# Null key's score in the last score column, and leaky spiking steps rewritten with one select-and-subtract instruction each

**Trace summary.** How to read it: one execution, slowest core, us unless ns; L and a number is a source line. 1 busy time by engine, 2 the same in 40 slices (tenths; PEclk the granted TensorE clock), 3 DMA queues, 4 the chain that set the end, 5 groups by cost and what they waited for, 6 DMA issues and landing times.

```text
span 1706.3 us, 40915 instructions
## 1 busy us (share of the span) xinstructions
PE 1442.9 (85%) x13614; PEld 1209.3 (71%) x13615; DVE 1303.1 (76%) x2393; ACT 911.1 (53%) x1960; POOL 922.1 (54%) x900
## 2 busy tenths in 40 slices
PE   1698999998869888767999999996899639999994
PEld 1577777777658777755888888874778527888883
DVE  3598989898864989998888888875888498444457
ACT  1455665555636555443555555553777426544444
POOL 1677777777744545433343443434887212777733
PEclk9799999999998989887999999997999669999997
DMA  6300000000002000000000000001000313222245
GB/s 182 78 6 5 5 5 5 5 5 5 4 7 71 0 0 0 0 1 24 7 6 5 6 6 5 6 7 41 16 13 14 121 41 96 90 95 94 92 145 178
DMA packets 89490, 63.64 MB, mean 37 GB/s; under 512 B 50766, under 2 KB 84305, under 8 KB 89426
## 3 DMA queue, kind: packets, MB, share of 16 engines
q1 hardware_dynamic: 82514, 44.98, 9.6%
q0 software_dynamic: 6912, 17.84, 3.4%
HBM read 39.18 MB, written 18.35 MB: 34 GB/s over the span
## 4 chain that ended last, share of the span: by engine, by line
PE 45%; DVE 20%; issue 15%; POOL 11%; ACT 5%; DMA 1%; SPq 1%; DVEq 1%; POOLq 0%; ACTq 0%
PE psQ L1987 7%; PE psW L1738 6%; PE psQ L1691 6%; PE psW L1969 4%; POOL masked_bias L645 4%; PE psS L1707 3%; POOL rq L659 3%; DVE mem L1315 2%; POOL qn L662 2%; DVE spk L1320 2%; PE psS L1753 2%; DVE mem L1317 2%; PE psT L1716 2%; DVE ex L1176 2%; PE psT L1668 2%
## 5 line engine op out<-in xcount | busy, mean ns | idle before, releaser
L632 POOL TENSOR_TENSOR pn<-ex,rden 128x1024 f32<-128x1024 f32 x64 | 122.0, 1906 | 325.2 <-DVE rden L1204 325.2
L1738 PE MATMUL psW<-wout,oT 128*128 128x256 f32 x1536 | 209.1, 289 | 22.4 <-ACT oT L845 19.6
L1738 PEld LDWEIGHTS psW<-wout,oT 128*128 128x128 f32 x1536 | 190.7, 191 | 37.6 <-ACT oT L845 18.3
L1691 PE MATMUL psQ<-wq,xT 128*128 128x512 f32 x768 | 203.5, 417 | 0.0
L839 ACT ACTIVATE ex<-ex 128x1040 f32<-128x1040 f32 x64 | 68.6, 1072 | 197.5 <-DVE ex L1176 197.5
L1987 PE MATMUL psQ<-W,exT 128*128 (+1 forms) x624 | 172.6, 412 | 0.1
L682 POOL TENSOR_TENSOR hT<-hf,hT 128x512 fp32r<-128x512 f32 x64 | 105.2, 1647 | 121.6 <-ACT hT L913 121.6
L1691 PEld LDWEIGHTS psQ<-wq,xT 128*128 128x128 f32 x768 | 149.5, 202 | 30.2
L645 POOL TENSOR_TENSOR masked_bias<-bias_t,negmask 128x1024 f32<-128x1024 f32 x64 | 140.1, 2189 | 0.2
L1707 PE MATMUL psS<-pT,vv 64*64 64x256 f32 x1024 | 124.4, 382 | 6.7 <-ACT pT L823 6.7
L1987 PEld LDWEIGHTS psQ<-W,exT 128*128 128x128 f32 x624 | 110.9, 191 | 19.4 <-issue 0.4
(11 more groups left out here) (288 smaller groups left out, 3739.2 us busy)
## 6 DMA issues: line engine op xcount, KB each, us to landing
both<-results SPq DMA_DIRECT2D x16, 512.0 KB, 8.6
raw_w<-W SPq DMA_DIRECT2D x27, 256.0 KB, 4.7
vv<-vp SPq DMA_DIRECT2D x256, 16.0 KB, 1.8
xf<-xf_all SPq DMA_DIRECT2D x4, 1024.0 KB
out<-X SPq DMA_DIRECT2D x8, 512.0 KB, 2.9
X<-x SPq DMA_DIRECT2D x1, 3584.0 KB, 16.0
raw_q<-Wq SPq DMA_DIRECT2D x2, 1024.0 KB, 6.4
bvv<-v_all SPq DMA_DIRECT2D x128, 16.0 KB, 1.8
```

Source lines behind the costliest of these rows:

```text
L632: nc.gpsimd.tensor_tensor(pn[:], ex[:, :, 0:S], rden[:].unsqueeze(2).to_broadcast([P, H, S]), ALU.mult).then_inc(sem("t_pn"), 1)
L1691: mm = nc.tensor.matmul(psQ[:, half, :], xT[u][:, k, :], wq[w][:, k, half * 512:half * 512 + 512], start=(k == 0 and j == 0), stop=(k == K ...
L1738: mm = nc.tensor.matmul(psW[:, 0:D], oT[u][:, c, :], wout[w][:, c, :], start=(u == 0 and c == 0 and w == 0), stop=(u == 1 and c == CH - 1))
```

**Timings so far.**

| what | value |
|---|---|
| time, median of 3 runs (lowest, highest) | 1705.47 us (1703.48, 1706.47) |
| profiled execution: its time, its span | 1708.24 us, 1706.3 us |
| busy over the span: TensorE, VectorE, ScalarE, GpSimd | 85%, 76%, 53%, 54% |
| 800 to 1060 us (layer 1 attention): TensorE busy | 258.62 of 260 us, granted clock 0.99 |
| 66 to 360 us (layer 0 attention): TensorE, VectorE, GpSimd busy | 261.31, 262.09, 228.84 of 294 us, clock 0.98 |
| 660 to 690 us (one feed-forward group): TensorE, VectorE busy | 26.14, 27.11 of 30 us, clock 0.90 |
| start of the first spiking step of two successive groups | 666.81 and 697.49 us |
| ScalarE's half of `cT` in the group between them | 683.74 us, 1.02 us long |
| start of TensorE's `psW` L1738 of two successive tiles, layer 1 | 949.99 and 961.90 us |

**Task.**

```python
# attention, layers 0 and 1 (layer 0 has l2-normalised q and k)
sim = einsum('bhid,bjd->bhij', q, k) * scale        # j: null key + 64 keys
sim = sim + attn_bias                               # null column: one bias per head
sim = where(causal, neg, sim); sim = where(m, sim, neg)
attn = softmax(sim, axis=-1)
out = einsum('bhij,bjd->bhid', attn, v)
...
# feed-forward of layer 0
h = square(relu(einsum('bsd,fd->bsf', x, W_fc)))
y = einsum('bsf,df->bsd', h, W_proj)
def step(mem, _):
    reset = spike_fn(mem - THRESHOLD)               # u > 0
    mem_new = BETA * mem + y - reset * THRESHOLD    # 0.9, 1.0
    spk = spike_fn(mem_new - THRESHOLD)
    return (mem_new, spk)
_, spks = scan(step, zeros_like(y), None, length=5)
return sum(spks, axis=0) / 5
```

**Modification.** In attention, the null key's score goes into column 64 of `ex` (in layer 0 by the addition of its bias that was there already, in layer 1 by a new copy of 16 elements). The maximum and the subtraction then run over 65 columns instead of 64; the separate maximum (`mm16`) and the separate subtraction of the null column are gone. In the spiking part the state is kept as (threshold reset minus leaky sum) with changing sign, so that reset and subtraction are one `scalar_tensor_tensor`, and the count another: 13 instructions a group (1 `tensor_scalar`, 12 `scalar_tensor_tensor`) for 17.

```diff
+FIRES = 3 * LIF_STEPS - 2
...
-                        reach(pool, sem("t_snr"), 2 * t - 2)
+                        reach(pool, sem("t_snr"), t - 1)
...
-                reach(act, sem("f_lif"), 13 * g)
+                reach(act, sem("f_lif"), FIRES * g)
...
-                            dve.wait_ge(sem("t_snr"), 2 * t + 1)
-                            nc.vector.tensor_tensor(sn[par][:], sn[par][:], nbias[:], ALU.add).then_inc(sem("t_snr"), 1)
-                            dve.wait_ge(sem("t_snr"), 2 * t + 2)
+                            dve.wait_ge(sem("t_snr"), t + 1)
+                            nc.vector.tensor_tensor(ex[:, :, S], sn[par][:], nbias[:], ALU.add).then_inc(sem("t_null"), 1)
+                        else:
+                            nc.vector.tensor_copy(ex[:, :, S], sn[par][:]).then_inc(sem("t_null"), 1)
+                        dve.wait_ge(sem("t_null"), done + t + 1)
                         dve.wait_ge(sem("t_left"), done + t + 1)
-                        nc.vector.tensor_reduce(m16[:], keys, AX.X, ALU.max).then_inc(sem("t_m0"), 1)
+                        nc.vector.tensor_reduce(m16[:], ex[:], AX.X, ALU.max).then_inc(sem("t_m0"), 1)
                         dve.wait_ge(sem("t_m0"), done + t + 1)
-                        nc.vector.tensor_tensor(mm16[:], m16[:], sn[par][:], ALU.max).then_inc(sem("t_m1"), 1)
-                        dve.wait_ge(sem("t_m1"), done + t + 1)
-                        nc.vector.tensor_tensor(keys, keys, mm16[:].unsqueeze(2).to_broadcast([P, H, S]), ALU.subtract)
-                        nc.vector.tensor_tensor(ex[:, :, S], sn[par][:], mm16[:], ALU.subtract).then_inc(sem("t_sub"), 1)
+                        nc.vector.tensor_tensor(ex[:], ex[:], m16[:].unsqueeze(2).to_broadcast([P, H, S + 1]),
+                                                ALU.subtract).then_inc(sem("t_sub"), 1)
...
             def fire(g, n):
                 done = sem("f_lif")
-                reach(dve, done, 13 * g + n)
+                reach(dve, done, FIRES * g + n)
                 if n == 0:
                     dve.wait_ge(sem("f_y"), g + 1)
-                    reach(dve, sem("f_count"), 4 * g)
-                kind, k = (2, 0) if n == 0 else ((n - 1) % 3, (n - 1) // 3 + 1)
-                if kind == 2 and k >= 2:
-                    dve.wait_ge(sem("f_count"), 4 * g + k - 1)
-                if kind == 0:
-                    src = cur if k == 1 else mem
-                    ins = nc.vector.scalar_tensor_tensor(mem[:], src[:], LIF_BETA, cur[:], ALU.mult, ALU.add)
-                elif kind == 1:
-                    ins = nc.vector.tensor_tensor(mem[:], mem[:], spk[(k + 1) % 2][:], ALU.subtract)
+                    reach(dve, sem("f_x1"), g)
+                    ins = nc.vector.tensor_scalar(count[:], cur[:], LIF_THRESHOLD, None, ALU.is_gt)
+                elif n % 3 == 0:
+                    ins = nc.vector.scalar_tensor_tensor(count[:], minus[:], -LIF_THRESHOLD, count[:], ALU.is_lt, ALU.add)
+                elif n == 1:
+                    ins = nc.vector.scalar_tensor_tensor(step[:], cur[:], LIF_BETA, cur[:], ALU.mult, ALU.add)
+                elif n == 2:
+                    ins = nc.vector.scalar_tensor_tensor(minus[:], cur[:], LIF_THRESHOLD, step[:], ALU.is_gt, ALU.subtract)
+                elif n % 3 == 1:
+                    ins = nc.vector.scalar_tensor_tensor(step[:], minus[:], LIF_BETA, cur[:], ALU.mult, ALU.subtract)
                 else:
-                    src = cur if n == 0 else mem
-                    ins = nc.vector.tensor_scalar(spk[k % 2][:], src[:], LIF_THRESHOLD, None, ALU.is_gt)
+                    ins = nc.vector.scalar_tensor_tensor(minus[:], minus[:], -LIF_THRESHOLD, step[:], ALU.is_lt, ALU.add)
                 ins.then_inc(done, 1)
-                if kind == 2 and k > 0:
-                    dve.wait_ge(done, 13 * g + n + 1)
-                    if k == 1:
-                        reach(dve, sem("f_x1"), g)
-                        ins = nc.vector.tensor_tensor(count[:], spk[0][:], spk[1][:], ALU.add)
-                    else:
-                        dve.wait_ge(sem("f_count"), 4 * g + k - 1)
-                        ins = nc.vector.tensor_tensor(count[:], count[:], spk[k % 2][:], ALU.add)
-                    ins.then_inc(sem("f_count"), 1)
```

More of the change, by code:

```diff
@@ L254, in build @@
         m16 = sb("work", "m16", [P, H], F32)
-        mm16 = sb("work", "mm16", [P, H], F32)
         ex = sb("work", "ex", [P, H, S + 1], F32)
@@ L271, in build @@
         cur = sb("ffn_work", "cur", [P, G4 * D], F32)
-        mem = sb("ffn_work", "mem", [P, G4 * D], F32)
-        spk = [sb("ffn_work", f"spk{i}", [P, G4 * D], BF16) for i in range(2)]
+        step = sb("ffn_work", "step", [P, G4 * D], F32)
+        minus = sb("ffn_work", "minus", [P, G4 * D], F32)
         count = sb("ffn_work", "count", [P, G4 * D], BF16)
@@ L1295, in add_to_x @@
             def add_to_x(g):
-                dve.wait_ge(sem("f_count"), 4 * g + 4)
+                dve.wait_ge(sem("f_lif"), FIRES * g + FIRES)
                 rows = X[:, bass.ts(g, G4), :]
@@ L1342, in ffn @@
                         for n in (2 * f, 2 * f + 1):
-                            if n < 13:
+                            if n < FIRES:
                                 fire(g - 1, n)
@@ L1366, in last_group @@
             def last_group(i):
-                for n in {-1: range(0, 4), 0: range(4, 9), 1: range(9, 13)}.get(i, ()):
+                for n in {-1: range(0, 4), 0: range(4, 9), 1: range(9, FIRES)}.get(i, ()):
                     fire(GROUPS - 1, n)
```

**After the run.** Run time went down by 1.7%.

| | before | after |
|---|---|---|
| median of 8 runs | 1705.40 us | 1676.86 us |
| profiled execution: time, span | 1708.24, 1706.3 us | 1673.38, 1671.5 us |
| ratio after/before, 95% interval | | 0.9833, 0.9822 to 0.9844 |

The change takes 28.5 us off. The prediction was 1648 us, with a range from 1628 to 1668 us: the direction came true, half of the size did not.

A forecast was written before the change was run, and what follows sets the result against it. It took TensorE to bound layer 1's attention, VectorE's late cT the feed-forward groups, and steps held by GpSimd layer 0's attention. Savings of 39 + 7 + 11 = 57 us gave 1648 us, range 1628 to 1668.

The forecast's parts named there:

- 39 us from the feed-forward groups: Feed-forward part: TensorE's wait for cT and its slow products vanish, 6.6 us at each of six group boundaries, 39 us.
- 7 us from the passage into layer 1: Behind the last feed-forward group, where VectorE sets the start of layer 1: another 7 us come off.
- 11 us from layer 0's attention: Layer 0's attention: earlier sum and earlier end of GpSimd's qn save 0.35 us on each of 32 tiles, 11 us.
- fused spiking steps keep 1.22 us whatever GpSimd does: Feed-forward spiking part on VectorE: twelve steps of about 1.22 us and one of 0.69, unaffected by GpSimd.
- forecast moment of `cT`: Feed-forward group: VectorE's steps end near 684, so cT is there at 686.0 us, before TensorE is free at 686.5.
- 0.3 us to the earlier sum: Layer 0's attention: the hold passes to the next small VectorE step, so the sum starts only about 0.3 us earlier.
- 0.1 us to an earlier end of `qn`: Layer 0's attention: GpSimd's qn ends 0.1 us earlier in each tile.
- the hold was expected on `qmx`: Layer 0's attention: GpSimd's hold passes from the removed 16-element subtraction (1.88 us) to the next VectorE step, a small tensor_scalar.
- layer 1's attention gives little: Layer 1's attention: TensorE is busy 258.62 of 260 us, so what VectorE saves there is worth nothing.

**Why the prediction was wrong.**

The prediction said 1648 us from three terms: 39 us from the feed-forward groups, 7 us from the passage into layer 1, 11 us from layer 0's attention. The kernel came to 1676.86 us, 28.5 us less than before.

**The step that failed: fused spiking steps keep 1.22 us whatever GpSimd does.** This was read off one old instruction of the same kind, which averaged 1.215 us while the subtractions beside it averaged 1.88 us. The difference was not the kind but the place. GpSimd makes its subtraction `hT` eight times a group, and seven of these begin while a VectorE piece is running; that piece keeps its length, and the one that starts behind it is lengthened by 0.98 us. The old fused step was often the piece already running: one started at 673.34 us and took 1.21, `hT` began at 673.72, and the subtraction behind, from 674.59, took 2.20. In the new order the same instruction takes 2.20 us in one place of the group and 1.21 in another. Seven pieces of 0.98 us fell between the first spiking step and `cT` before the change, and seven still do: `cT` starts 22.45 us behind the first step, against 22.74 before. So TensorE's wait is 4.02 us instead of 4.33, its first product still takes 2.93 us (the granted clock is 0.50, the level of 1.2 GHz, behind the wait in both kernels), and a group is 30.45 us long instead of 30.7. The averages had counted the holds as the price of the removed instructions. The forecast moment of `cT`, too, took 2.35 us for the normalisation `c`, which is its held length; unheld it takes 1.38. By the unheld lengths the 17 old instructions come to 16.0 us (nine of 0.69, eight of 1.22) and the 13 new ones to 15.3: there was hardly anything to win. Put alone into the kernel before, the spiking part gave 5.4 us, of which the groups' 1.3 us are seen in the trace; the other 4 stay open.

The main cause of the miss is GpSimd's hold, and that is shown. With `hT`'s subtraction of 512 columns replaced by a power of 8 columns, which takes GpSimd no less time and holds nothing, the changed kernel ran at 1640.62 us, 36.2 us lower, the fused steps took 1.22 to 1.28 us on average, and between groups TensorE's wait was gone and the first product took 1.55 us at full granted clock. The same replacement in the kernel before gave 1664.43 us, 40.9 us less. A gain of that order exists, but it belongs to the hold and not to the form of the spiking steps: the two kernels without it are 23.8 us apart, which the attention part's 24.5 us explain. Even without the hold the forecast 39 us were too much for the groups: in the kernel before their eight `cT` then span 176.6 us instead of 206.0, 29.4 less, and the rest of the 40.9 comes behind the last `cT`. The replacement changed both the operation and its size; which of the two lifts the hold isn't separated.

The Trainium skill, "SBUF — State Buffer", "Who interferes with whom", says that a VectorE instruction with two SBUF inputs contends with a GpSimd instruction that reads SBUF, and that the order of issue decides who blocks. By that rule the fused steps, with two SBUF inputs each, are exposed like the subtractions, and the trace agrees: the step that started before `hT` kept its 1.21 us, the one behind it took 2.20. It doesn't agree for every GpSimd instruction that reads SBUF: beside the power `rq`, which also reads SBUF, steps with two SBUF inputs took 0.17 and 0.19 us.

**Right, but sized too small: layer 0's attention.** The main cause of the 28.5 us is here. Put alone, the attention part gave 24.5 us (1681.68 against 1706.14). The mechanism was forecast in the main: the 16-element subtraction of the null column stood behind the large one and was held until GpSimd's `qn` ended (1.88 us); with it gone the hold passes to a later small step. The prediction left out that the exponential waited for that subtraction: in one tile ScalarE stood idle 4.41 us for it before and 2.10 us after. The forecast gave 0.3 us to the earlier sum and 0.1 us to an earlier end of `qn`. The sum starts 0.66 us behind the end of `qn` instead of 1.18, which is 0.52; `qn` itself shortens from 2.42 to 2.25 us on average, another 0.17; and the tile as a whole went from 13.47 to 12.76 us, 0.71 less. The 0.3 was too small on two counts: the hold was expected on `qmx`, so that `vp` was still to follow it; in fact `qmx` of one element passed in 0.15 us and `vp` was held (1.86 us), so that both were out of the way when `qn` ended; and VectorE no longer waits 0.29 us for the exponential. The hold on `vp` still costs time: the exponential ends at 251.82 us, but the sum stands behind `vp` in VectorE's order and starts at 253.14; no run moved it ahead. That order and not amount of work brings most of the gain is shown: with the two subtractions merely swapped in the kernel before, all instructions kept, the kernel took 1691.95 us, 14.2 us less. The other 10 us came with merging and dropping.

**Right: layer 1's attention gives little.** TensorE sets its pace, at 11.75 us a tile before and 11.73 after (four tiles of `pn` from 855 us, and from 826 us).

**Missed: the passage into layer 1.** The 7 us that the prediction took off behind the last group stood on the same averages. From the last `cT` to the first spiking step of the last group it takes 43.6 us instead of 44.1. From that step to the end of layer 1's attention it takes 404.9 us instead of 407.3, but the same instructions took 404.5 us in the run where only the two subtractions were swapped, so those 2.4 us can't be put down to the change.

The Trainium skill, "GPSIMD Engine Reference", "Key points", names the same sharing of SBUF interfaces, with VectorE instructions in a 2-port mode or with two SBUF inputs. VectorE instructions with a single SBUF input are held here as well: the old thresholds took 1.67 us against 0.69, and the `tensor_scalar` of layer 0 beside `masked_bias`, with 16 elements, took 0.58 us before and 0.95 after on average. That fits the first kind; that they ran in such a mode no run shows.

**What to carry to other kernels.**

Before an instruction's mean length is used as its price, look at single ones of the same shape: where one takes 1.22 and another 2.20 us, the difference belongs to a neighbour, and removing the instruction only hands it to the next. In this kernel the hold fell on the piece that started behind the one already running, so read both engines' rows together. A hold costs what the instruction it falls on keeps waiting, so the cheap repair is the order: put the step that others wait for ahead of the neighbour's start (14.2 us here), and let a step that nobody awaits take the hold. What stands behind that step on its own engine is still delayed.

**What the runs showed of the hardware.**

GpSimd's holds are not all alike. A subtraction of 512 columns lasting 1.3 to 2.4 us lengthened the VectorE piece that started behind it by 0.98 us, and was itself held by the piece already running: the `hT` that began at 673.72 us, 0.83 us before that piece's end, lasted 1.99 us, and one with VectorE idle beside it 1.29. `qn`, 1,024 columns, held a 64-element step for about 1.65 us (1.86 against 0.21). A power of 8 or 16 columns held none of the steps beside it, though it lasted 1.6 to 2.9 us in the rows here: in layer 0 the small steps with two inputs ran inside it at full pace. Of the kernel after, VectorE and GpSimd:

```profile
247.98 0.19 DVE L1168 TENSOR_TENSOR ex<-sn,nbias 128x16 f32<-128x16 f32 x1
...
247.19 2.91 POOL L659 TENSOR_TENSOR rq<-qmx,mhalf 128x16 f32<-128x16 f32 x1
```

That a power leaves VectorE free was used for the replacement in the feed-forward part; whether by its operation or its size, no run here shows. Seen from the other side, `qn` took 2.25 us on average when the large subtraction ended early and 2.50 when it ended late.
